# A fused depthwise convolution and fp8 FFN: two channels instead of one between the transposes and the first FFN blocks

## The edit

In PE's step, the first group of convolution channels grows from one to two, and the second shrinks from two to one. The waits for xt and for the casts of the FFN blocks move with the last channel of each group. The order of the channels, and the programs of all other engines, stay as they are.

```diff
                     if now:
                         to_channels(r, c)
-                    convs(r, c, t, 0, 1, (lambda: ffn1_free(r, c, 0)) if now else None)
+                    convs(r, c, t, 0, 2, (lambda: ffn1_free(r, c, 0)) if now else None)
                     if now:
                         ffn1(r, c, 0)
                         ffn1(r, c, 1)
-                    convs(r, c, t, 1, 3, (lambda: ffn1_free(r, c, 2)) if now else None)
+                    convs(r, c, t, 2, 3, (lambda: ffn1_free(r, c, 2)) if now else None)
                     if now:
                         ffn1(r, c, 2)
```

## The computation

```python
x = x + _L0_conv_ref(_ln_c(x), kernel)       # conv(y) + y, per channel
t = _to_tokens(x)
h = relu(_qlinear(_ln_t(t), W1, b1))
t = t + _qlinear(h, W2, b2)

def _qlinear(x, W, b):
    y = q_acc(jnp.einsum('bsk,nk->bsn', q_mul(x), q_mul(W)))
    return q_acc(y + q_mul(b))
```

## Where the time went without the edit

| | before |
|---|---|
| time, median of 3 (range) | 3966.97 us (3966.25 to 3972.7) |
| profiled execution: its own time, its span | 3973.12 us, 3971.4 us |
| PE busy | 3161.4 us (80%) |
| VectorE (DVE) busy | 3606.2 us (91%) |
| ScalarE (ACT) busy | 2923.8 us (74%) |
| GpSimd (POOL) busy | 1719.5 us (43%) |
| DMA | 714.63 MB, mean 180 GB/s |
| chain that ended last | PE 55%, ACT 32%, issue 7%, DMA 4%, DVE 1% |
| mean granted TensorE clock | 0.966 |

### Its profile

One profiled execution on the slowest core, in us unless ns is written; L12 is line 12 of the kernel. 1 busy time (PEld: TensorE's weight loads), 2 busy tenths in 40 slices (PEclk: granted clock), 3 DMA queues, 4 the chain that ended last, 5 costly groups with the idle time before them and its releaser, 6 DMA issues.

```text
span 3971.4 us, 87474 instructions
## 1 busy us (share of the span) xinstructions
PE 3161.4 (80%) x24902; PEld 2497.4 (63%) x24902; DVE 3606.2 (91%) x12635; ACT 2923.8 (74%) x6204; POOL 1719.5 (43%) x915
## 2 busy tenths in 40 slices
PE   4588888878887888878888888887888888889977
PEld 3476666666666666666666666666666666667744
DVE  6559999989999999989999999999999999999998
ACT  5457777777777777777777777777777777777665
POOL 0004444444444444444444444444444444445555
PEclk9999999999999999999999999999999999999955
DMA  5565666666666666666666666666666666665533
GB/s 178 172 184 173 187 190 187 188 176 185 184 189 181 188 187 179 188 182 184 186 188 186 185 188 183 189 184 186 187 185 187 186 195 193 190 182 173 164 107 91
DMA packets 277355, 714.63 MB, mean 180 GB/s; under 512 B 34809, under 2 KB 34914, under 8 KB 276834
## 3 DMA queue, kind: packets, MB, share of 16 engines
q1 hardware_dynamic: 271394, 694.12, 59.6%
q10 hardware_dynamic: 5440, 14.45, 1.1%
HBM read 539.84 MB, written 168.59 MB: 178 GB/s over the span
## 4 chain that ended last, share of the span: by engine, by line
PE 55%; ACT 32%; issue 7%; DMA 4%; DVE 1%; ACTq 1%; SPq 0%; POOLq 0%; DVEq 0%
PE conv_ps L384 34%; ACT images L474 14%; PE hid_ps L349 13%; ACT hid L453 9%; PE y_ps L362 8%; ACT xt L445 4%; ACT y L461 4%; DMA band_ring<-bands 2%; DMA xn<-in_x 1%; ACTq L173 1%; DVE stats L596 0%; DVE images L577 0%; PE xt_ps L336 0%; SPq L272 0%; ACT images L484 0%
## 5 line engine op out<-in xcount | busy, mean ns | idle before, releaser
L384 PE MATMUL conv_ps<-images,band_ring 112*112 112x222 f32 (+1 forms) x9216 | 2062.5, 363 | 516.0 <-ACT xt L445 391.2
L384 PEld LDWEIGHTS conv_ps<-images,band_ring 112*112 112x112 f32 x9216 | 1567.0, 179 | 807.6 <-issue 566.1
L453 ACT ACTIVATE hid<-hid_ps 128x896 f16<-128x896 f32 x1344 | 1225.4, 912 | 507.1 <-PE hid_ps L349 507.1
L234 POOL TENSOR_TENSOR xf<-xf,images 112x768 f32<-112x768 f32 x448 | 979.9, 2187 | 1245.8 <-DVE hid L585 895.9
L240 POOL TENSOR_TENSOR xf<-xf,y 112x768 f32<-112x768 f32 x448 | 736.3, 1644 | 1001.9 <-DVE y L616 1000.4
L640 DVE SCALAR_TENSOR_TENSOR xq<-xf,stats,xt_ps 112x96 fp8e5<-112x96 f32 x3584 | 844.3, 310 | 0.0
L362 PE MATMUL y_ps<-w2t,hid 128*128 128x96 f16 x10752 | 635.0, 211 | 173.2 <-ACT y L461 172.2
L362 PEld LDWEIGHTS y_ps<-w2t,hid 128*128 128x128 f16 x10752 | 554.7, 100 | 328.8 <-ACT y L461 213.4
L474 ACT ACTIVATE images<-xn,neg_mean,rstd 112x96 f32<-112x96 f32 x1792 | 722.9, 544 | 19.8 <-DVE neg_mean L632 19.8
L349 PE MATMUL hid_ps<-xt,w1t 96*128 96x448 fp8e5 x2688 | 696.5, 369 | 27.6 <-ACT xt L445 19.4
L461 ACT ACTIVATE y<-y_ps 112x384 f16<-112x384 f32 x896 | 443.2, 495 | 366.9 <-PE y_ps L362 365.3
(11 more groups left out here) (50 smaller groups left out, 597.1 us busy)
## 6 DMA issues: line engine op xcount, KB each, us to landing
band_ring<-bands SPq DMA_DIRECT2D x768, 294.0 KB, 5.2
xn<-in_x SPq DMA_DIRECT2D x448, 336.0 KB, 3.5
xf<-in_x SPq DMA_DIRECT2D x448, 336.0 KB, 4.8
out<-xf SPq DMA_DIRECT2D x448, 336.0 KB, 3.9
bands<-images ACTq DMA_DIRECT2D x4, 3528.0 KB, 15.2
xf<-in_L_ffn_W SPq DMA_DIRECT2D x2, 144.0 KB, 3.0
xf<-in_L_conv_kernel SPq DMA_DIRECT2D x3, 3.4 KB
xf<-in_L_ffn_b SPq DMA_DIRECT2D x1, 42.0 KB, 3.4
```

Source lines behind the costliest of these rows:

```text
L234: pool.tensor_tensor(x2, x2, images[:, b, i, :, cols].rearrange("p c w -> p w c"), ALU.add).then_inc(with_conv, 1)
L384: mm = pe.matmul(dst[:, :, lo:hi], band_ring[:, n % BAND_RING, PAIR * dx + i, :], images[:, m % 2, :, ch, lo + dx - 1:hi + dx - 1], start= ...
L453: nc.scalar.activation(hid[:, c % 2, TOK * j:TOK * (j + 1)].rearrange("p (u n) -> p u n", u=2), hid_ps[:, k, :, 0:HALF * H], ACT.Identity) ...
```

## Forecast, written ahead of the run

PE and ScalarE share the chain, with VectorE the next bound; 0.37 us a step over 418 steps is 155 us, and 3967 - 155 = 3812 us, with 8 chances in 10 for 3745 to 3905 us.

## On the chip

The edit saved 3.4% of the run time.

| | before | after |
|---|---|---|
| time, median of 4 (range) | 3969.84 us (3966.25 to 3972.96) | 3838.4 us (3822.77 to 3845.43) |
| ratio, 95% interval | | 0.9664 (0.9632 to 0.9695) |
| profiled execution: its time, its span | | 3838.16 us, 3836.4 us |
| mean granted TensorE clock | 0.966 | 0.958 |

The account below looks back on a forecast made before the run.

Parts of the forecast that it names:

- The main cause: PE's step: one of two channels moves into PE's 1.08 us wait for xt, so y comes up to 1.13 us sooner.
- at most 0.55 us: Ceiling per step: VectorE busy 7.77 us of an 8.32 us step; 0.47 us of it is its wait for std.
- 0.37 us: Gain taken per overlapping step, below the 0.55 us ceiling because some of the std wait stays.
- the next bound: VectorE comes next once ScalarE's 0.77 us wait for y nearly goes; busy 2893.3 of 3100 us.
- 0.18 us of the 0.55 us: Part not taken as gain: PE sometimes late for the first FFN block, so some of VectorE's std wait stays.
- its way to a slower kernel: Channel 1 wants its band sooner and delays first block, cast, std and VectorE: 0.17 us a step, 4040 us; slower 0.10.
- 418 steps: Steps where convolution and FFN overlap, each taken to gain 0.37 us, 155 us in all; start and end keep their times.

## Looking back

### Why the prediction was right, and where its reasons were not

The prediction was 3812 us, in a range of 3745 to 3905 us; the kernel takes 3838 us. The main cause of the outcome is the one it named. In the kernel before, PE had two convolution channels (2.26 us) between ScalarE's copy of xt (the transposed chunk, input of the FFN) and y (the FFN's second product, which ScalarE casts), while it stood idle for about 1.1 us ahead of that path. Moving one channel into the idle time starts y earlier. ScalarE's account of the step shows it (waits of 600 to 3000 us, over 286 steps before and 298 after): its wait for y goes from 216.3 us (0.76 us a step) to nothing, its wait for the first product goes from 332.8 to 466.5 us (1.16 to 1.57 us a step). The balance, 0.35 us a step, is just what the step lost (8.396 to 8.045 us). The waits, us in total, times, longest, first before and then after, where the wait for y has no line:

```profile
ACT hid L453 <- PE hid_ps L349: 332.8, 284, 2.6
ACT y L461 <- PE y_ps L362: 216.3, 284, 2.4
```

```profile
ACT hid L453 <- PE hid_ps L349: 466.5, 298, 4.8
```

That the filled idle time alone would do it is refuted: with that idle time still filled but the fourth channel put into the path from xt to y, the kernel took 4038 us, more than before the change. Its steps with four channels, which then have two of them in the path as before the change, took 9.48 us, where they took 8.42 us before and 8.16 us after it. So the path goes with about 0.26 us of the loss in such a step; the other 1.06 us come with the emptied gap between the halves of y and the second channel ahead of the first block, and their shares are open.

**What a step gains.** The prediction allowed at most 0.55 us, from VectorE's busy time of 7.77 us in a step of 8.32 us, and took 0.37 us. Measured are 0.35 us as the change stands, and 0.55 us with the bands in time, in both kernels (8.369 to 7.817 us). So the size of the ceiling was right. As a floor of fixed work it was not quite: with the bands in time, VectorE was busy for 7.89 us of a step without the change and for 7.70 us with it, at the same 28 instructions a step, and its idle time fell from 0.48 to 0.12 us. Why the same instructions were busy for less is open. Its busy time is the third number of these lines, without and with the change:

```profile
600.00:3500.00 2900.00, 2317.72 (x18902) 1856.27 (x18901) 2734.89 (x9699) 2229.55 (x4753) 1326.10 (x693) 0.99 0.63 187
```

```profile
600.00:3300.00 2700.00, 2394.49 (x18828) 1820.25 (x18828) 2659.07 (x9662) 2214.81 (x4733) 1322.30 (x691) 0.99 0.67 200
```

**What withheld the rest.** Here the prediction's reason failed. It called VectorE the next bound, and held 0.18 us of the 0.55 us back because PE, reaching the end of the moved channel about when xt is ready, would at times be late for the first FFN block and leave some of VectorE's wait for std (ScalarE's square roots for the norms). But with half of VectorE's rounding left out of the kernel after, 130 us less of its work, the time stayed (3836 against 3838 us). Nor was it PE's work: with the bands in time PE has the same two channels ahead of the first block, and the whole 0.55 us came. What held the step was the late bands, with the lower clock that followed some of them. With the first band load of each step issued ahead of the sync engine's other transfers, nothing else changed, the kernel after dropped to 3724 us, and the kernel before only to 3935 us:

| | bands as they were | first band issued first | gain |
|---|---|---|---|
| before the change | 3970 and 3974 us | 3935 us | 34 to 38 us |
| after the change | 3838 us | 3724 us | 114 us |
| gain of the change | 131 us | 211 us | |

In both kernels 26 us of the last column lie ahead of the first FFN chunk, where the convolution runs alone. In the 390 steps the earlier bands are worth 10 us before the change and 89 us after it.

Before the change a late band delayed PE only on its way into a wait for xt, which grew from 347.7 to 416.8 us when the bands came in time. After it, the slack is spent, and a late band delays the first FFN block, the cast, std and VectorE in turn. The prediction had this mechanism only as its way to a slower kernel, with a net loss of 0.17 us a step, and put it at nothing in its sum. It costs 0.20 us a step (0.55 less 0.35), which comes off the gain and does not turn it around. That the forecast of 0.37 us came so near to 0.35 us is thus partly luck: 0.18 us held back for one reason met 0.20 us lost for another.

**How many steps.** The prediction counted 418 steps, all those in which convolution and FFN overlap. The gain lies in the first 390; in the 28 that follow, after the first norm has ended, the steps take 196.1 us before and 197.0 us after. In the prediction's own terms: 0.35 x 390 = 137 us where it had 0.37 x 418 = 155 us, and the two traces differ by 135 us (spans 3971.4 and 3836.4 us). The count is the larger error of this sum, 28 steps of 0.35 us, or 10 us; the size per step is the other 8 us.

**Is VectorE the bound at last?** Once the bands are in time, half of its rounding less is worth 52 us (3724 to 3672 us), where it was worth nothing before. So it is, with 98% of busy time (2849 of 2900 us), but narrowly: of 0.26 us less work the step lost 0.125 us.

The Trainium skill, "Perfetto Trace Analysis", section "Identifying the Most-Contended Engine", says to find the engine with the highest occupancy and to optimize it first. By that rule VectorE, 93% busy after the change, comes first; the measurement differs, since 130 us less of its work bought nothing there and the order of DMA issues bought 114 us.

### What to carry to other kernels

Before work is moved into an engine's idle time, ask which other lateness that idle time was hiding: a wait of 44 us for bands cost next to nothing until the slack behind it was used, and then withheld 0.20 us of a gain of 0.55 us in each step. An engine that is 96% busy need not be the bound; take some of its work away and see whether the time moves or the wait grows. And count the steps in which every stage that closes the loop is running, not only the two that the change touches.

### What was not expected of the hardware

A late band can cost twice here, as TensorE's clock fell after some of them. One case in the kernel after, as the timeline shows it (start us, us, engine line, then what):

```profile
1057.83 0.69 PE L362 MATMUL y_ps<-w2t,hid 128*128 128x96 f16 x12 [0.95 <-ACT y L461]
...
1058.81 0.37 PE L336 MATMUL xt_ps<-ident,xq 112*128 112x112 bf16 x4 [0.29 <-DVE xq L640]
...
1060.77 3.93 PE L384 MATMUL conv_ps<-images,band_ring 112*112 112x224 f32 x12 [1.59 <-DMA band_ring<-bands]
...
1065.43 0.92 ACT L453 ACTIVATE hid<-hid_ps 128x896 f16<-128x896 f32 x1 [4.60 <-PE hid_ps L349]
...
1066.76 0.21 DVE L626 RECIPROCAL xt_ps<-std 112x8 f32<-112x8 f32 x1 [2.99 <-ACT std L494]
```

Busy times of the stretches ahead of the convolution and under it:

```profile
1057.00:1060.70 3.70, 1.06 (x16) 0.75 (x16) 3.70 (x15) 3.70 (x9) 1.64 (x1) 1.00 0.61 201
1060.70:1064.70 4.00, 3.93 (x13) 3.21 (x14) 3.07 (x10) 0.13 (x1) 2.19 (x1) 0.62 0.88 260
```

PE was busy 1.06 of 3.70 us, the last 1.59 us of its idle time behind a band, and in the next 4 us the granted clock was 0.62, so partly its lower level of 1.2 GHz. The two channels took 3.93 us, where 2.48 us is usual, and VectorE stood 2.99 us behind std. Such slow stretches, rows of the timeline with six or more convolution instructions of over 0.3 us each (0.21 us is usual), number 21 between 600 and 3500 us in the kernel after, 8 in the kernel before, and 5 with the first band issued first after the change. Of the 21, 16 come right after a wait for a band. The other 5 come once every 56 steps, where the loop of the program begins its next round, behind a pause of PE (5.37 us in one case); the 5 of the kernel with the early bands do too. The 16 took 4.15 us on average, 1.67 us more than the usual 2.48 us, which makes an estimate of 27 us of longer convolution in all. How much of that is in the 114 us was not measured. The Trainium skill, "TensorE: Matmul & The Clock Gate", section "HAM oscillation — how this bites in real kernels", tells of a wait for a DMA after which the next matmuls start at the lower clock; this trace agrees in that order of events (the granted clock 0.62 after the wait), though the band's 1.59 us were only the last of several pauses, 2.64 us together.

Less work can cost clock as well: with the second channel nearly left out the granted clock of 600 to 3500 us was 0.95, against 0.98 in the kernel after, though its PE had less work. It is likely one reason, beside the late bands, why that kernel stayed at 3801 us while the one with all channels and early bands took 3724 us; their shares were not measured.
